# Graph attention beside an attention block: ACT weighs all four heads of a gathered row, and DVE keeps only the one-hot matrices

**Trace summary.** One profiled execution on the slowest core, in us unless ns is written; L12 is line 12 of the kernel. 1 busy time (PEld: TensorE's weight loads), 2 busy tenths in 40 slices (PEclk: granted clock), 3 DMA queues, 4 the chain that ended last, 5 costly groups with the idle time before them and its releaser, 6 DMA issues. The chain is left out here.

```text
span 9800.8 us, 164617 instructions
## 1 busy us (share of the span) xinstructions
PE 6933.3 (71%) x43325; PEld 5090.6 (52%) x43326; DVE 6204.0 (63%) x13200; ACT 4969.3 (51%) x15752; POOL 4252.6 (43%) x4224
## 2 busy tenths in 40 slices
PE   3787824777777778974777367887887886777294
PEld 2677723555555556853666334444444442556294
DVE  1777765777667766742666767777777785775122
ACT  3444404666666663321555277887887882221031
POOL 0210045777777772002100067777777773331303
PEclk7888857988888888876999778898888896987597
DMA  3421125444444441003211133333333331000365
GB/s 92 111 62 48 51 32 120 112 112 112 113 112 113 112 110 52 27 22 80 60 60 60 52 108 98 95 98 99 95 97 98 95 101 53 11 11 4 112 212 168
DMA packets 490397, 827.82 MB, mean 84 GB/s; under 512 B 156320, under 2 KB 290175, under 8 KB 489000
## 3 DMA queue, kind: packets, MB, share of 16 engines
q0 software_dynamic: 184672, 495.03, 19.0%
q1 hardware_dynamic: 276680, 300.84, 10.6%
q10 hardware_dynamic: 28576, 27.53, 0.8%
HBM read 717.47 MB, written 107.25 MB: 84 GB/s over the span
## 5 line engine op out<-in xcount | busy, mean ns | idle before, releaser
L1881 POOL DMA_INDIRECT agg_got<-table,step_src x1664 | 1751.4, 1053 | 684.6 <-issue 468.6
L1144 POOL DMA_INDIRECT agg_got<-table,step_src x1664 | 1621.8, 975 | 523.5 <-issue 422.1
L1900 ACT ACTIVATE agg_wx<-agg_got,edge 128x65 f32<-128x65 f32 x6656 | 1638.2, 336 | 157.2 <-DMA agg_got<-table,step_src 143.9
L1162 ACT ACTIVATE agg_wx<-agg_got,edge 128x65 f32<-128x65 f32 x4992 | 1255.0, 336 | 782.2 <-DMA agg_got<-table,step_src 716.1
L1210 PE MATMUL pair<-agg_wx,agg_hot 128*128 128x260 f32 x3328 | 1049.9, 450 | 453.5 <-ACT agg_wx L1162 292.2
L2097 PE MATMUL pair<-agg_wx,agg_hot 128*128 128x260 f32 x3328 | 1047.2, 445 | 410.5 <-ACT agg_wx L1900 221.8
L2097 PEld LDWEIGHTS pair<-agg_wx,agg_hot 128*128 128x128 f32 x3328 | 656.7, 213 | 915.8 <-ACT agg_wx L1900 553.3
L549 PEld LDWEIGHTS pair<-select_tab,select_hot 128*128 128x128 bf16 x18816 | 982.6, 104 | 139.0 <-issue 114.5
L549 PE MATMUL pair<-select_tab,select_hot 128*128 128x100 bf16 x18816 | 1009.4, 218 | 61.1 <-DVE select_hot L621 58.5
L1210 PEld LDWEIGHTS pair<-agg_wx,agg_hot 128*128 128x128 f32 x3328 | 679.0, 220 | 676.4 <-ACT agg_wx L1162 455.9
L635 DVE TENSOR_TENSOR select_prod<-pair,select_mask 128x800 f32<-128x800 f32 x392 | 387.0, 987 | 502.9 <-PE pair L549 502.9
(11 more groups left out here) (537 smaller groups left out, 12288.6 us busy)
## 6 DMA issues: line engine op xcount, KB each, us to landing
select_low<-lo_row SPq DMA_DIRECT2D x392, 256.0 KB
exp_w<-in_e_w SPq DMA_DIRECT2D x105, 512.0 KB, 3.3
agg_got<-table,step_src POOLq DMA_INDIRECT x3328, 2.8
slot_x<-zeros ACTq DMA_DIRECT2D x1, 13440.0 KB, 68.3
exp_x<-slot_x SPq DMA_DIRECT2D x105, 128.0 KB
slot_y<-exp_y ACTq DMA_DIRECT2D x105, 128.0 KB, 2.5
table<-proj_t_tab SPq DMA_DIRECT2D x50, 130.0 KB, 1.9
agg<-start_rec SPq DMA_DIRECT2D x2, 3136.0 KB, 11.0
```

The costliest lines, as they stand in the source:

```text
L1144: pool.indirect_dma_start(rows(b["got"][:, step % U, :, :]), None, net.table, bass.IndirectOffsetOnAxis(ap=net.step_src[:, step:step + 1], ...
L1162: ins = act.activation(b["wx"][:, q % RING, i, h, :], b["got"][:, (2 * q + i) % U, h, :], ACT.Copy, scale=net.edge[:, bass.ds((it * PAIRS ...
L1881: pool.indirect_dma_start(rows(b["got"][:, step % U, :, :]), None, net.table, bass.IndirectOffsetOnAxis(ap=net.step_src[:, step:step + 1], ...
L1900: ins = act.activation(b["wx"][:, m % RING, i, h, :], b["got"][:, (2 * m + i) % U, h, :], ACT.Copy, scale=net.edge[:, bass.ds((j * SHARE * ...
```

**Timings so far.**

- time, median of three (range): 9807.2 us (9791.4 to 9811.8)
- the profiled execution: 9802.6 us, span 9800.8 us
- gathers of the changed stage, first to last begun: 1547.1 to 3724.7 us of the span
- busy over the whole span: PE 6933.3, DVE 6204.0, ACT 4969.3, POOL 4252.6 us
- weighing in the stage, ACT (line 1162): 4992 activations, 1255.0 us
- weighing in the stage, DVE (line 1294): 832 operations, median 287 ns

**Computes.**

```python
ez = jnp.exp(z - m[seg])                                    # four heads
...
agg = jax.ops.segment_sum(proj[src] * attn[:, :, None], tgt, num_segments=n)
```

**Modification.** ACT weighs all four heads. DVE's product for the fourth head goes, and with it DVE's wait for the arrival of the rows; its one-hot operation now gives the signal `hot`. POOL no longer waits for `hot` before it fills a buffer again. The number of buffers and the order on each engine stay.

```diff
-    A_HEADS = 3
...
                     if step >= U and step % SET == 0:
                         pool.wait_ge(s["weighed"], step - U + SET)
-                        pool.wait_ge(s["hot"], (step - U + SET) // 2)
...
-                        for h in range(A_HEADS):
+                        for h in range(H):
                             ins = act.activation(b["wx"][:, q % RING, i, h, :], b["got"][:, (2 * q + i) % U, h, :], ACT.Copy,
...
                     dve.tensor_tensor(b["hot"][:, q % RING, :, :], net.const("iota").unsqueeze(1).to_broadcast([P, 2, P]),
-                                      net.step_dst[:, bass.ds(step, 2)].unsqueeze(2).to_broadcast([P, 2, P]), ALU.is_equal)
-                    arrived(dve, it, q)
-                    g = 2 * q % U
-                    dve.tensor_tensor(b["wx"][:, q % RING, :, A_HEADS:H, :], b["got"][:, g:g + 2, A_HEADS:H, :],
-                                      net.edge[:, bass.ds(step * H, 2 * H)].rearrange("p (i h) -> p i h", h=H)[:, :, A_HEADS:H].unsqueeze(3).to_broadcast([P, 2, H - A_HEADS, HW]),
-                                      ALU.mult).then_inc(s["hot"], 1)
+                                      net.step_dst[:, bass.ds(step, 2)].unsqueeze(2).to_broadcast([P, 2, P]), ALU.is_equal).then_inc(s["hot"], 1)
```

**Predicted.** POOL's queue of gathers was taken to pace the changed stage; 0 to -5 us at the start, +1 at the end and perhaps a few us of shorter gathers meant no visible change: 9803 us, range 9780 to 9823.

**After the run.** New time over old: 0.9967, so close to no change.

The changed kernel takes 9773.6 us (median of 11 runs, 9761.3 to 9780.5) against 9806.8 us before (11 runs, 9789.6 to 9824.8): a ratio of 0.9967 with a 95% interval of 0.9958 to 0.9976, 33 us faster. The profiled execution has a span of 9759.7 us, 41 us less than that of before.

What follows compares the result with a forecast made beforehand.

Steps and rivals of the forecast that it cites:

- POOL's gathers set the pace of the changed stage: In the changed stage POOL's queue of gathers paces: 1664 x 1.253 = 2085 us of the 2178 us.
- POOL's wait for DVE is worth nothing beyond the start: Changed stage: of 29.6 us shown in 80 gaps 5.6 are real, 5.2 at the start, most of it lost again.
- ACT has room for the fourth head: Changed stage: ACT gains 416 us of activations in idle time, busy about 326 of 400 us, 82%.
- The way to slower, POOL waiting for a later variance: Changed stage: ACT's turned copies and variance come later; 1 us in each of 49 rounds gives 9856 us; chance slower 0.13.
- Perhaps a few us of shorter gathers: Changed stage: gathers perhaps a few us shorter in all; about 37 us over the median counted within the path.
- The stages behind the changed one keep their times: Stages after the changed one: no term in the sum, which names only the changed stage's start, end and gathers.

**Why the prediction was wrong.**

The forecast was no change, 9803 us, with 9780 to 9823 as its range; the kernel came out at 9773.6 us, 33 us faster (ratio 0.9967, 0.9958 to 0.9976). The main cause is that the 832 products are gone from DVE, but it works in two ways, and the larger of them lies outside the stage that was changed. With a product of the same size put back on data that nobody reads, and everything else as changed, the kernel was back at 0.9998 of the time before (0.9988 to 1.0007).

- **POOL's gathers set the pace of the changed stage: right.** 1664 gathers of about 0.95 us with 0.30 us between them still fill 2165.5 us from first to last, and POOL was busy 306 of 400 us after, 307 before.
- **POOL's wait for DVE is worth nothing beyond the start: right.** With the wait put back into the changed kernel the ratio to before was 0.9967, the same as without it. At the start there was even less to have: POOL's one wait for a variance there grew from 12.4 to 13.2 us.
- **ACT has room for the fourth head: right.** The forecast was about 326 us busy in 400; it was 324.6, and its waits for landings fell from 716.1 to 373.9 us.
- **The way to slower, POOL waiting for a later variance: did not happen.** The time between the variance and POOL's operation shrank from 3.3 to 2.7 us in the rounds looked at, and the only wait for it is still the one at the start.
- **"Perhaps a few us of shorter gathers": mis-sized.** The prediction had about 37 us of gathers over the median (36.0 by its own numbers) and took that time as given; the product made some of it. Counted above 950 ns it was 41.0 us in all before and 31.5 after, 9.5 us less. In the three profiles with a product of full size the stage took 2189.1, 2195.8 and 2189.2 us, mean 2191.4. In the five without it took 2178.0 to 2182.9, mean 2179.8. That is 11.5 us, and 832 memsets of one column in the product's place did not bring them back (2178.5). In the traces it goes with what DVE reads: gathers beside no DVE operation with two inputs from SBUF took 950 ns in the mean and 974 at most before, 950 and 970 after, and without the product there are 740 of them in place of 520. No run changed only where an operation reads from, so for the product that part rests on these counts.
- **The stages behind the changed one keep their times: wrong. This is the larger failed step, and it was never written as a term of the sum.** The state-space stage, a later one that contains the second layer's weighted sum over the edges, took 2580.4 us before and 2533.5 after with the same text. In these runs its time goes with where DVE's loop lies in the program. The four kernels whose DVE program has its old length took 2561 to 2580 us there, and those with 832 instructions less 2531 and 2534. The changed kernel with 64 instructions put ahead of the loop took 2560.5, with 128 it took 2532.8. So here it is the place and not the length: 64 added undo what taking 832 away did, and 128 added change nothing (2532.8 against 2533.5). 832 are six and a half times 128. The mean of the five profiles with the longer stage is 2567.2, that of the three with the shorter 2532.4: 34.8 us. The other 12 of the 46.9 us between the first two profiles are within the scatter: profiled again, the kernel before took 2567.5.
- **The final stage gave some back.** It took 667 to 673 us in the four kernels with DVE's program at its old length and 681 to 684 in the four others, means 669.2 and 682.8: 13.6 us lost. Its granted TensorE clock was 0.90 in the first four and 0.88 in the others. It did not follow the place of the loop as the state-space stage did (684.4 with 64 added, 681.1 with 128), so what decides it stays open.

The sum of the three is -11.5 - 34.8 + 13.6 = -32.7 us, against 33.1 us measured. That it comes so close is partly luck: the terms come from single profiles, which differ by 7 to 13 us for one kernel, and the other stages differ from profile to profile by up to about 11 us in no order.

The eight traces show part of how the place acts. DVE's sequencer stands still 0.35 to 0.37 us longer at records 128 to 130 apart, and each time a packet of 8192 bytes of the instruction queue began 1.06 to 1.90 us later. In the changed stage 832 instructions less took away six such packets (81 with the memsets, 75 without) and 128 more added one (76): 59 and 64 bytes an instruction, an estimate from these counts, which puts about 128 to 139 instructions into a packet. The pauses come in the longer and the shorter stage alike, but some 65 records apart, and it differs with the place what stands behind one. In the five longer profiles four of the five found in a turn (104, 233, 361 and 664) have a sum into `agg` 7 to 14 records behind them, preceded by 0.77 to 0.84 us of idle time of DVE in place of 0.41 to 0.48. In the three shorter ones only one of the four found (38) has a longer gap of DVE just behind it, 0.55 us in place of 0.19. A turn took 185.3 us in the mean of eleven with 64 added and 182.2 with 128, 3.1 us less. The gaps named here make up 1.1 us of it; how the rest follows from them is not shown. The TensorE clock granted in this stage moved with it, 0.865 to 0.879 in the five longer profiles and 0.883 to 0.887 in the three shorter, and how much of the time is the clock's is not shown. As the kernels with 64 and 128 added differ in DVE's program alone, the clock can be a link of the chain but not its start.

The stage times alone would fit a period of 256 instructions as well as one of 128 (832 is three times 256 and 64 more, so with nothing and with 128 added the loop lies 64 to either side of its old place). The pauses 128 to 130 records apart decide for the shorter one. A second queue of instructions moved 71 packets of 16384 bytes in every run; which engine it serves is not shown.

**What to carry to other kernels.**

When work leaves an engine, ask besides its own time what ran beside it: here gathers issued by POOL took 986 ns in the mean beside DVE operations with two SBUF inputs and 950 beside none, and moving such an operation to ACT paid (11.5 us of some 2190) though DVE was not the limit. A difference of a few tenths of a per cent may come from stages that the edit did not touch; compare all stages in both traces before a cause is named, and put the removed instructions back as ones that do nothing, or shift the program by half a packet and a whole one, to see whether the place of a loop decides.

**What the runs showed of the hardware that was not expected.**

- Shifting DVE's program by 64 instructions changed a stage much later in it by 27 us (2560.5 against 2533.5 us); shifting it by 128 changed nothing (2532.8 us). The state-space stage repeats its loop every 180 to 188 us, and in each turn 19 packets of 8192 bytes were moved in the instruction queue, in the kernels with the longer stage and the shorter alike.
- Of the 50 longest gathers before, 48 stand just behind POOL's own short operation, beside DVE operations that scale a row of 256 columns by one number a partition and add another row: the 50 behind that operation had a mean of 1216 ns, against 950 for gathers beside no operation with two inputs from SBUF.
- It matters when the operation runs. Of the 484 gathers before whose whole first 0.1 us ran beside a DVE operation with two SBUF inputs, 58% took 980 ns or more; of the 290 that had one beside them from 0.8 to 0.9 us, 3%.
- Two profiles of one kernel differed by 6.7 us in the changed stage and 12.9 in the state-space stage, while its timed ratio to itself was 1.0008 (0.9997 to 1.0019).
